# Opening of a fused conditional FFN kernel: mixing weights on four row quarters, and low rank B laid out by one transfer per matrix

## What was changed

The expert weights now lie on all 128 partitions: quarter r (32 partitions, four parts of eight experts) holds row r of every four rows. The mixing is 32 multiplications of 32 rows, each quarter into a bank of its own, with the weight repeated four times along its columns, so that one copy per batch of a group moves all four rows. The copies of the other tiles' blocks follow at once. The multiplications on `warm_ones` ahead of the conditioning are left out, GpSimd's subtraction for low rank B waits for `att_bias`, and VectorE converts the first weights behind the first bias addition instead of ahead of it. Low rank B is read back by one transfer per matrix over 128 partitions.

```diff
-        cond_w_parts = sb("cond_w_parts", [STACKED, S // OB, P], F32R, early)
+        cond_w_parts = sb("cond_w_parts", [P, OC, GB, S], F32R, early)
...
-        def mix_cells(src, q, b, g0, g1):
-
-            cells = src[q * S:(q + 1) * S, :].rearrange("p (o g b) -> p b g o", g=GROUPS, b=GB)[:, b, g0:g1]
-            blocks = mix[b * S:(b + 1) * S, g0:g1, b * S:(b + 1) * S].rearrange("p g (o q) -> p q g o", q=OB)[:, q]
-            return blocks, cells
+        def mix_cells(b, g0, g1):
+
+            cells = ps[b * S:(b + 1) * S, 0:OB, :].rearrange("p r (o g b) -> p b g o r", g=GROUPS, b=GB)[:, b, g0:g1]
+            return mix[b * S:(b + 1) * S, g0:g1, b * S:(b + 1) * S].rearrange("p g (o r) -> p g o r", r=OB), cells
...
-            for half in range(2):
-                sp.dma_start(plain(lr_b4[half * 2 * R:(half + 1) * 2 * R]),
-                             lr_b_rows.rearrange("m v r n -> (v r) m n")).then_inc(lrb_laid, 16)
+            for m in range(2):
+                sp.dma_start(plain(lr_b4[:, m, :]),
+                             lr_b_rows[m].rearrange("v r n -> (v r) n").unsqueeze(0).to_broadcast([2, 2 * R, I])
+                             ).then_inc(lrb_laid, 16)
...
-            for o in range(S // OB):
-                last = mm(ps[:, MIX_BANK, o * B:(o + 1) * B], cond_w_parts[:, o, :], att_parts[:], start=True, stop=True)
-            last.then_inc(mix_mm, 1)
+            for o in range(OC):
+                for r in range(OB):
+                    rows = slice(r * STACKED, (r + 1) * STACKED)
+                    last = mm(ps[:, r, o * B:(o + 1) * B],
+                              cond_w_parts[rows, o].rearrange("k b i -> k (b i)"),
+                              att_parts[rows, :], start=True, stop=True)
+                    if o == OC - 1:
+                        last.then_inc(mix_mm, 1)
...
-            keep_clock(4)
             pe.wait_ge(mix_ready, 2)
             condition(0)
...
+            activation(att_hi[:], ps[:, TURN_BANKS[0], 0:B], copy).then_inc(att_hi_ready, 1)
+
+            act.wait_ge(mix_mm, OB)
             act.wait_ge(mix_zero, 1)
-            for q in range(2, OB):
-                for b in range(GB):
-                    last = activation(*mix_cells(ps[:, MIX_BANK, :], q, b, 0, TG), copy)
+            for b in range(2, GB):
+                last = activation(*mix_cells(b, 0, TG), copy)
             last.then_inc(mix_ready, 1)
...
+            spread_rest(2)
+            act.wait_ge(aggb_mm, 1)
+            activation(agg_b[:, 0:TILE], ps[:, BIAS_BANK, :], copy).then_inc(aggb_ready, 1)
+            spread_rest(3)
...
             pool.wait_ge(lrb_hi, 1)
+            pool.wait_ge(att_ready, 2)
             nc.gpsimd.tensor_tensor(lr_b_parts[:, :, 1, :], stage_lr_b[:], plain(lr_b_parts[:, :, 0, :]),
                                     ALU.subtract).then_inc(lrb_ready, 1)
...
-            v.tensor_scalar(att[:, PARTS // 2:, :], probs[:].unsqueeze(1).to_broadcast([B, PARTS, EXPERTS]),
+            v.tensor_scalar(att[:], probs[:].unsqueeze(1).to_broadcast([B, OB * PARTS, EXPERTS]),
                             stat[:, 2:3], None, ALU.mult).then_inc(soft, 1)
...
-            for q in range(2):
-                for b in range(GB):
-                    last = v.tensor_copy(*mix_cells(ps[:, MIX_BANK, :], q, b, 0, TG))
+            for b in range(2):
+                last = v.tensor_copy(*mix_cells(b, 0, TG))
             last.then_inc(mix_ready, 1)
+            for b in range(2):
+                v.tensor_copy(*mix_cells(b, TG, GROUPS)).then_inc(mix_rest, 1)
```

More of the change, by code:

```diff
@@ L42 @@
 LRC = R * I // P
-MIX_BANK, BIAS_BANK = 5, 4
-FIRST_BANK = (6, 3, 7, MIX_BANK)
+TURN_BANKS, BIAS_BANK = (6, 5), 4
+FIRST_BANK = (6, 5, 7, 3)
 EARLY = 6
@@ L68 @@
 ROUND_SCALE, ROUND_MIN = 2.0 ** 20, 1.5 * 2.0 ** 14
-COND_WIDTHS = (B, P, P, EXPERTS, 1, 1, EXPERTS, 1, 1)
+COND_WIDTHS = (B, P, P, EXPERTS, 1, 1, EXPERTS, 1, 1, 1)
 PARTS = 4
@@ L76 @@
 OB = P // S
+OC = S // OB
 def width(ic):
@@ L138, in build @@
         early = ExitStack()
[L139 to L142, removed]
-        cond_w_parts = sb("cond_w_parts", [STACKED, S // OB, P], F32R, early)
+        pad_gate = sb("pad_gate", [P, 2 * HC * I - (3 + GB) * OC * S], F32, early)
+        cond_w_sb = sb("cond_w_sb", [P, OC * S], F32, early)
+        cond_w_left = sb("cond_w_left", [P, OC * S], F32, early)
+        cond_w_hi = sb("cond_w_hi", [P, OC * S], F32R, early)
+        cond_w_parts = sb("cond_w_parts", [P, OC, GB, S], F32R, early)
         cond_in_sb = sb("cond_in_sb", [P, COND_COLS], F32, early)
@@ L148, in build @@
         probs = sb("probs", [B, EXPERTS], F32, early)
-        att = sb("att", [B, PARTS + PARTS // 2, EXPERTS], F32, early)
-        att_hi = sb("att_hi", [STACKED, B], F32R, early)
-        att_parts = sb("att_parts", [STACKED, B], F32R, early)
+        att = sb("att", [B, OB * PARTS, EXPERTS], F32, early)
+        att_hi = sb("att_hi", [P, B], F32R, early)
+        att_whole = sb("att_whole", [P, B], F32, early)
+        att_parts = sb("att_parts", [P, B], F32R, early)
         att_t = sb("att_t", [EXPERTS, B], F32, early)
@@ L160, in build @@
         stage_ctx_w = sb("stage_ctx_w", [P, S], F32, early)
-        used = 4 * (COND_COLS + 2 * B + (2 + PARTS * 3 // 2) * EXPERTS + 3 * B + 6 + S + TILE + SPARE + HC * 2 * R
+        used = 4 * (COND_COLS + 2 * B + (2 + OB * PARTS) * EXPERTS + 4 * B + 6 + S + TILE + SPARE + HC * 2 * R
                     + GROUPS + P + S + S)
@@ L171, in build @@
         early.close()
-        cond_sb, w0_sb, w1_sb, w2_sb, b0_sb, b1_sb, b2_sb, w_sign, att_sign = (
+        cond_sb, w0_sb, w1_sb, w2_sb, b0_sb, b1_sb, b2_sb, w_sign, att_sign, att_kept = (
             cond_in_sb[0:rows, COND_AT[n]:COND_AT[n] + COND_WIDTHS[n]]
-            for n, rows in enumerate((P, P, P, P, P, P, B, STACKED, STACKED)))
+            for n, rows in enumerate((P, P, P, P, P, P, B, P, P, P)))
         phase2 = ExitStack()
@@ L244, in build @@
         mix_mm = sem("mix_mm")
-        mix_ready, mix_saved, mix_rest = sem("mix_ready"), sem("mix_saved"), sem("mix_rest")
-        att_hi_ready, att_parts_ready, att_zero = sem("att_hi_ready"), sem("att_parts_ready"), sem("att_zero")
+        mix_ready, mix_rest = sem("mix_ready"), sem("mix_rest")
+        att_whole_ready = sem("att_whole_ready")
+        att_hi_ready, att_parts_ready = sem("att_hi_ready"), sem("att_parts_ready")
         att_bias_zero = sem("att_bias_zero")
@@ L583, in _ @@
             pe.wait_ge(ident_loaded, 16)
-            pe.wait_ge(att_zero, 1)
-            for at, to in ((PARTS // 2, 3), (0, 2)):
-                nc.tensor.transpose(ps[0:STACKED, to, 0:B], att[:, at:at + PARTS, :].rearrange("b n k -> b (n k)"),
+            for to in TURN_BANKS:
+                nc.tensor.transpose(ps[:, to, 0:B], att[:].rearrange("b n k -> b (n k)"),
                                     ident[0:B, 0:B]).then_inc(att_tr, 1)
@@ L604, in condition @@
                     to = FIRST_BANK[c] if t == 0 else c
-                    if to == MIX_BANK:
-                        pe.wait_ge(mix_saved, 1)
+                    if t == 0 and to == BIAS_BANK - 1:
+                        pe.wait_ge(mix_rest, GB)
                     for g in range(t * TG, (t + 1) * TG):
@@ L822, in _ @@
                     if t + 1 < TILES and j == TG - 2:
-                        if t == 0:
-                            pe.wait_ge(mix_rest, OB * GB)
                         condition(t + 1)
@@ L897, in _, with spread_rest @@
             activation(lr_b_parts[:, :, 0, :], stage_lr_b[:], copy).then_inc(lrb_hi, 1)
-            act.wait_ge(att_tr, 2)
-            activation(att_hi[:], ps[0:STACKED, 3, 0:B], copy).then_inc(att_hi_ready, 1)
-            act.wait_ge(mix_mm, 1)
+            act.wait_ge(att_tr, 1)
+            activation(att_hi[:], ps[:, TURN_BANKS[0], 0:B], copy).then_inc(att_hi_ready, 1)
+            act.wait_ge(mix_mm, OB)
             act.wait_ge(mix_zero, 1)
-            for q in range(2, OB):
-                for b in range(GB):
-                    last = activation(*mix_cells(ps[:, MIX_BANK, :], q, b, 0, TG), copy)
+            for b in range(2, GB):
+                last = activation(*mix_cells(b, 0, TG), copy)
             last.then_inc(mix_ready, 1)
+            def spread_rest(b):
+                activation(*mix_cells(b, TG, GROUPS), copy).then_inc(mix_rest, 1)
             def split_high(t, c):
@@ L933, in _ @@
             swap_parts(0)
-            def spread_rest(q):
-                act.wait_ge(mix_saved, 1)
-                for b in range(GB):
-                    activation(*mix_cells(mix_kept[:], q, b, TG, GROUPS), copy).then_inc(mix_rest, 1)
             def down_weights_high():
@@ L1050, in _ @@
                     activation(a_buf[0:k, ic % 2, :], a_buf[0:k, ic % 2, :], ACT.Silu).then_inc(silu_ready, 1)
-                    if t == 0 and 4 <= ic < 4 + OB:
-                        spread_rest(ic - 4)
                     if t == TILES - 1 and W_SPREAD <= ic < W_SPREAD + HC:
```

(44 more changed lines are left out.)

## The program it belongs to

```python
# x (64, 32, 512), embedding (64, 128), weight (8, 32, 32), bias_k (8, 32)
h = gelu(gelu(embedding @ W0 + b0) @ W1 + b1)
att = softmax(h @ W2 + b2)                                     # (64, 8)
agg_w = einsum('bk,koi->boi', att, weight); agg_b = att @ bias_k
y = einsum('boi,bih->boh', agg_w, x) + agg_b[:, :, None]       # conditioning

def qlinear(x, q, scale, A, B):
    return x @ ((q - 7.5) * scale * 0.005).T + 0.02 * (x @ A @ B)
x = x + qlinear(silu(qlinear(y, gate)) * qlinear(y, up), down)  # H 512, I 1376, R 32
# then a grouped convolution over x, and an fp8 linear layer added to x
```

## The kernel as it stood

| what | value |
|---|---|
| time, median of 3 | 373.22 us |
| the profiled execution's own time | 373.0 us |
| its span | 371.2 us |
| TensorE busy | 361.3 us (97%) |
| VectorE / ScalarE / GpSimd busy | 243.1 / 190.3 / 78.7 us |
| share of TensorE in the chain that ended last | 93% |
| mean granted TensorE clock | 0.999 |
| start of the first mixing multiplication | 8.70 us |
| start of the first conditioning multiplication | 12.03 us |
| first tile's input `x` landed | 3.4 + 6.8 us |

### Its profile

One profiled execution on the slowest core, in us unless ns is written; L12 is line 12 of the kernel. 1 busy time (PEld: TensorE's weight loads), 2 busy tenths in 40 slices (PEclk: granted clock), 3 DMA queues, 4 the chain that ended last, 5 costly groups with the idle time before them and its releaser, 6 DMA issues.

```text
span 371.2 us, 5798 instructions
## 1 busy us (share of the span) xinstructions
PE 361.3 (97%) x2209; PEld 301.0 (81%) x2210; DVE 243.1 (65%) x409; ACT 190.3 (51%) x345; POOL 78.7 (21%) x68
## 2 busy tenths in 40 slices
PE   7999999999999999999999999999999999998994
PEld 3777887999888879998888789988888899997331
DVE  4949989436576664265766642737888822688995
ACT  5667797202656653035555641345667510066972
POOL 4000000021222332111422241113233221142040
PEclk9999999999999999999999999999999999999999
DMA  7997693495220000222200002326000299968288
GB/s 230 344 270 245 192 299 119 152 302 87 42 44 0 0 2 1 44 42 42 44 1 2 0 0 33 52 44 155 0 3 1 65 276 279 195 153 195 85 188 267
DMA packets 82476, 41.72 MB, mean 112 GB/s; under 512 B 52417, under 2 KB 72785, under 8 KB 82321
## 3 DMA queue, kind: packets, MB, share of 16 engines
q1 hardware_dynamic: 69072, 37.70, 37.4%
q10 hardware_dynamic: 12624, 1.82, 3.1%
q0 software_dynamic: 752, 1.84, 2.8%
HBM read 26.55 MB, written 14.80 MB: 111 GB/s over the span
## 4 chain that ended last, share of the span: by engine, by line
PE 93%; DVE 4%; ACT 1%; issue 1%; DVEq 0%
PE ps L675 44%; PE ps L660 25%; PE ps L690 6%; PE ps L608 4%; PE ps L710 3%; PE ps L870 3%; PE ps L666 2%; PE ps L712 2%; PE ps L850 1%; PE ps L623 1%; PE ps L568 1%; DVE v_plus L1506 1%; DVE q_fp L1525 1%; DVE amax L1383 0%; DVE v_plus L1513 0%
## 5 line engine op out<-in xcount | busy, mean ns | idle before, releaser
L660 PE MATMUL ps<-down_w,h_hi 128*128 128x288 f32 (+1 forms) x352 | 76.2, 297 | 0.0
L660 PE MATMUL ps<-down_w,h_lo 128*128 128x288 f32 (+1 forms) x352 | 74.7, 293 | 0.0
L675 PE MATMUL ps<-x_hi,gate_w 128*128 128x512 f32 (+1 forms) x176 | 69.9, 397 | 0.0
L675 PE MATMUL ps<-x_lo,gate_w 128*128 128x512 f32 (+1 forms) x176 | 69.6, 396 | 0.0
L675 PE MATMUL ps<-x_hi,up_w 128*128 128x512 f32 (+1 forms) x176 | 69.6, 396 | 0.0
L675 PE MATMUL ps<-x_lo,up_w 128*128 128x512 f32 (+1 forms) x176 | 69.3, 394 | 0.0
L1146 POOL TENSOR_TENSOR h_lo<-a_buf,h_hi 128x512 fp32r<-128x512 f32 (+1 forms) x33 | 42.7, 1295 | 90.0 <-ACT h_hi L984 90.0
L660 PEld LDWEIGHTS ps<-down_w,h_hi 128*128 128x128 f32 (+1 forms) x352 | 57.2, 189 | 1.1
L660 PEld LDWEIGHTS ps<-down_w,h_lo 128*128 128x128 f32 (+1 forms) x352 | 56.1, 188 | 0.0
L1435 DVE TENSOR_TENSOR a_buf<-a_buf,b_buf 128x512 f32<-128x512 f32 (+1 forms) x44 | 49.0, 1113 | 9.2 <-ACT a_buf L1050 8.1
L1157 POOL TENSOR_TENSOR x_nat<-y_buf,x_nat 128x512 f32<-128x512 f32 x15 | 20.8, 1385 | 117.0 <-DVE y_buf L1314 117.0
(11 more groups left out here) (196 smaller groups left out, 486.5 us busy)
## 6 DMA issues: line engine op xcount, KB each, us to landing
x_nat<-in_x SPq DMA_DIRECT2D x4, 1024.0 KB, 6.9
out<-x_nat SPq DMA_DIRECT2D x15, 256.0 KB, 4.5
turned<-x_nat SPq DMA_DIRECT2D x12, 256.0 KB, 3.3
x_nat<-in_down_q SPq DMA_DIRECT2D x11, 256.0 KB, 4.0
x_nat<-in_gate_q SPq DMA_DIRECT2D x10, 256.0 KB, 6.4
x_nat<-in_up_q SPq DMA_DIRECT2D x10, 256.0 KB, 6.6
edges<-zeros SPq DMA_DIRECT2D x4, 512.0 KB, 9.3
xt_own<-turned SPq DMA_DIRECT2D x6, 256.0 KB, 3.4
```

The costliest lines, as they stand in the source:

```text
L660: last = mm(ps[:, 4 + 2 * (j % 2) + m, 0:HALF + R], part[0:k, ic, j * P:(j + 1) * P], down_w[0:k, ic, m, :], start=first, stop=end)
L675: last = mm(ps[0:k, bank(ic, 2 * m), :], w[:, H * ic + c * k:H * ic + (c + 1) * k], part[:, c, :], start=c == 0 and part is x1_hi, stop=c ...
```

## Expected

TensorE was taken to bound nearly the whole span. Mixing ending near 10.7, then bias multiplication and copies side by side, put conditioning near 11.6, 0.4 us earlier (about 1 us with better overlap), less small costs: 372.6 us, range 371.9 to 374.7.

## On the chip

The edit cost 6.5% of the run time.

The changed kernel takes 397.49 us (median of 4 runs, 397.34 to 397.59); the kernel before took 373.34 us beside it. The ratio is 1.0647, 95% interval 1.0634 to 1.0661: 24 us slower.

The account below looks back on a forecast made before the run.

Parts of the forecast that it names:

- I expect the transfer over all partitions to make up for that: Layout of low rank B: the 128-partition transfer was to offset a store starting some 1.7 us later; no separate size given.
- The 7.9 us that it set for the layout: Layout of low rank B, behind its store: the time the transfer was taken to need to land, 7.9 us.
- The strongest way to the other side: Opening: fp32 weight loads don't overlap between quarters, 32 multiplications take 4.3 us, kernel 375.2 us; slower by over 0.2%: 0.30.
- Mixing at the pace of the 32 multiplications near the end: Opening on TensorE: 32 mixing multiplications at the late kernel's 1.91 us, ending at about 10.7 instead of 9.8.
- The bias product: Opening on VectorE: holding back GpSimd's subtraction should return the time lost beside it, from 1.34 us for 512 elements.
- The copies: Opening, spreading copies: two per engine of 128 elements instead of eight of 32, estimated at 0.7 us per engine.
- The attention block: Ahead of the mixing: a slightly larger attention block was to take back 0.1 us of the gain.
- the 11.6 of the sum: End of the opening: conditioning was to start near 11.6 instead of 12.03, 0.4 us earlier.
- the bias multiplication of 1.12 us: Opening, after the mixing: takes 1.12 us and runs side by side with the new copies before conditioning.
- The store of low rank B: Ahead of the layout: the store was to start some 1.7 us later, counted against the change.
- A microsecond won or lost before them should reach the end: Before the conditioning multiplications at 12.03 us: TensorE hardly pauses afterwards, so each microsecond should carry through to the end.

## Review

### Why the prediction was wrong

The prediction was 372.6 us (371.9 to 374.7), the time 397.49 us. The main cause is the new transfer that lays out low rank B. Its source has the dimensions 2 (the repeat), 64 rows and 1376 values; it took 32.85 us to land where the two transfers before took 6.1 and 9.7, and TensorE stood still for 23.2 us ahead of the first low rank multiplication. The transfer put alone into the kernel before gave 397.15 us, and the change with the old transfers back took 374.85. What slows it is that the source's slowest dimension counts 2. With low rank B stored twice, so that 128 rows lie one behind the other and go into the same partitions, the transfer landed in 7.25 us with 0.94 of the DMA engines busy, and the kernel took 373.63 us; with one unused row after the first 64, which makes the source 2 by 64 without any repeat, it took 32.95 us at a share of 0.17, and the kernel 401.99 us. Counts between 2 and 64 were not tried. In the changed kernel the share was 0.14 and 0.12 while the transfer had the queue nearly to itself, about 2 of 16 engines. The Trainium skill, in "DMA: Bandwidth & Descriptors", has this rule: the section "Why a DMA increments its semaphore by 16 and not by 1" says that the number of engines is the largest one up to 16 that divides the slowest dimension of both sides, and the section "Rules for kernel authors" names a leading repeat of c copies as a case that keeps a transfer on at most c engines. The shares of 0.14 and 0.12 agree with 2 of 16 (0.125), and the run with the gap shows that the repeat itself is not needed for it.

Point by point:

- "I expect the transfer over all partitions to make up for that" is the step that failed. It took the 128 partitions of the destination for the spread over the engines and didn't look at the source's dimensions, which stood in the diff. The 7.9 us that it set for the layout was the median of two transfers of 6.1 and 9.7 us, and the low rank multiplication needs both.
- The strongest way to the other side was taken to be weight loads that don't overlap between quarters, with 375.2 us. They do overlap: 32 multiplications took 1.08 us, as the eight before took 1.07. The real danger, the layout of low rank B, was named just ahead of it, and dismissed in one sentence. The range, up to 374.7, left out even the time of the rival that it did name.
- Mixing at the pace of the 32 multiplications near the end (1.91 us), ending near 10.7, was too slow; it ended at 9.90. The section "The mechanism" of "TensorE: Matmul & The Clock Gate" in the Trainium skill says that a weight load overlaps running multiplications where the row group differs. The trace agrees: 34 ns for each of the 32, though one of their fp32 weight loads shows 0.19 us.
- The bias product was to get back the time that it loses beside GpSimd, and did: 0.68 us instead of 1.34. The copies were put at 0.7 us per engine and took 0.55 and 0.57. The attention block was to cost 0.1 us; the mixing started at 8.82 instead of 8.70. So conditioning started at 10.79, not at the 11.6 of the sum: the gain there was undersized, 1.24 us instead of 0.4. (The sum itself had a slip: the bias multiplication of 1.12 us, behind a mixing that ends at 10.7, would have ended at 11.8.)
- The store of low rank B was to start 1.7 us later and started 1.8 us later (11.49 instead of 9.69), but took 4.34 us instead of 5.9, so that the layout was issued only 0.26 us later. The lateness was no part of the loss.
- The low clock was no term of the sum. TensorE's granted clock fell to 1.2 GHz in the wait; the first multiplications after it took 0.63 us where they take 0.39 at 2.4 GHz, and the chain lost 1.7 us more until the clock was back.
- "A microsecond won or lost before them should reach the end" left out that TensorE soon needs the layout: before, it landed near 26.0 us, 1.0 us ahead of TensorE's first use of it. In the changed kernel the gain went into the wait, since an engine that comes 1.2 us earlier to a transfer that is late only waits longer. With the old transfers put back and all else of the change kept, TensorE came to the layout near 26.2 us, but in the profiled execution it landed at 28.24. TensorE waited 2.0 us, the clock fell there too, which cost some 1.7 us more, and the kernel took 374.85 us (ratio 1.0046, interval 1.0025 to 1.0067), a little slower than before. Why the old transfers took 11.75 us there instead of 9.7 was not shown.
- Whether the gain reaches the end where the layout is early enough stays open. With the rows stored twice the layout came at 26.5 us, and TensorE's last multiplication ended 0.75 us earlier than before (365.34 instead of 366.09). But the one time of that kernel, 373.63 us, can't be told from that of the kernel before: 6.5 us follow that multiplication, where 5.1 did before. In the one profile of each of the four kernels with the new opening this last stretch is 5.9 to 6.5 us, in those of the two with the old opening 5.1 and 5.2; the cause of that is not known.

### What to carry to other kernels

Read a transfer's dimensions as the instruction has them, on both sides: a slowest dimension of 2, from a repeat or from a gap, leaves most of the DMA engines idle, whatever the number of partitions. Where one transfer is to replace two, keep the long dimension outermost, or lay the rows so that the two dimensions become one. When a stretch ahead of a transfer's deadline is made shorter, look at how much slack the transfer had: here it had about 1 us, the 1.2 us won used that up, and when the transfer then landed 2 us later than before, TensorE waited and lost its full clock as well.

### What was not expected of the hardware

One unused row in DRAM between two blocks of 64 rows made the same load 4.5 times slower (7.25 to 32.95 us). The slow transfers also held up their queue: the next issue on SyncE took 12.11 us, where the same issue before took 0.59; in the two other runs with a slowest dimension of 2 it took 11.09 and 11.21 us. And 32 multiplications in four row quarters took no longer than eight in one (1.08 and 1.07 us), weight loads of fp32 included.
